# Signs of the first two down chunks prepared on GpSimd, and the down projection's passes in another order

## The edit

GpSimd, after it has issued the transfers of `up`, turns the first 512 columns of `gq` and, once all transfers have landed, of `uq` into -1, 0 or 1 in f16 (`signs_only`: a maximum with -1 and a minimum with 1, two `ft` at a time), and multiplies them in place, chunk by chunk. VectorE takes its signs for chunks 0 and 1 from there and no longer makes them. TensorE's `down` does all passes with the high part of 128 tokens and then those with the low part, and waits for the low part only ahead of these. The fillers ahead of the down projection go from 20 to 12.

```diff
@@ -28,6 +28,7 @@
 HALF = N // 2
 LAST_C = B - 2
 FIRST_C = 3
+POOL_C = 2
 OC = TT * P
 SCALE = HD ** -0.5
 LN_EPS = 1e-5
@@ -36,7 +37,7 @@
 TINY = 1e-12
 SIG_STEPS = 65536.0
 WARM_START, WARM_FIRST, WARM_XQ, WARM_GATE = 20, 10, 35, 16
-BUSY_UP, BUSY_GATED, BUSY_PRODUCT, BUSY_TILE, BUSY_DOWN = 10, 8, 52, 9, 20
+BUSY_UP, BUSY_GATED, BUSY_PRODUCT, BUSY_TILE, BUSY_DOWN = 10, 8, 52, 9, 12
 SIGN_BIT, ONE16 = -0x8000, 0x3C00
 MASKED = -1e30
 MASK_FLOOR = -1e29
@@ -201,7 +202,7 @@
             red_in_done red_ready
             gate_ready gate_done gmax_done g_scaled gq_done gq_abs_done up_ready up_done sig_done rq_done h_done
             u_scaled h_scaled u_sign_in uq_abs_done hq_done o_done o_scaled
-            oq_done x_done sign_done signed_done oh_done ol_done oq_first oq_second signed_first oh_first ol_first x_first sign_first down_ready ys_done x_stored y_added0 y_added1 y_added2 y_added3 ys_last y_last scale_done""".split()
+            oq_done x_done sign_done signed_done oh_done ol_done oq_first oq_second signed_first oh_first ol_first g_sign_done down_ready ys_done x_stored y_added0 y_added1 y_added2 y_added3 ys_last y_last scale_done""".split()
         s = {n: sem(n) for n in names}
         x_in = [s[f"x_in{k}"] for k in range(4)]
         ctx_in_done = [s["ctx_in0"], s["ctx_in1"]]
@@ -383,6 +384,25 @@
             up_signs(3)
             up_signs(5)
 
+            early = slice(0, POOL_C * OC)
+
+            def signs_only(a, thirds):
+                for k in thirds:
+                    fts = slice(2 * k, 2 * k + 2)
+                    last = pool.tensor_scalar(a[:, fts, early].bitcast(f16), a[:, fts, early], -1.0, 1.0, ALU.max, ALU.min)
+                return last
+
+            signs_only(gq, range(FT // 2)).then_inc(s["g_sign_done"], 1)
+            pool.wait_ge(s["u_sign_in"], 16 * FT)
+            signs_only(uq, range(FT // 2)).then_inc(s["g_sign_done"], 1)
+            pool.wait_ge(s["g_sign_done"], 2)
+            for c in range(POOL_C):
+                cols = slice(c * OC, (c + 1) * OC)
+                for k in range(FT // 2):
+                    fts = slice(2 * k, 2 * k + 2)
+                    last = pool.tensor_tensor(gq[:, fts, cols].bitcast(f16), gq[:, fts, cols].bitcast(f16), uq[:, fts, cols].bitcast(f16), ALU.mult)
+                last.then_inc(s["sign_done"], 1)
+
             pool.wait_ge(s["x_stored"], 16 * LAST_C)
             for c in range(LAST_C):
                 pool.wait_ge(s["ys_done"], c + 1)
@@ -640,10 +660,10 @@
                 for _ in range(n):
                     pe.matmul(bank[4], ident16[:, :], wdT[0][:, 0:TT, :].rearrange("p f n -> p (f n)"), start=True, stop=True)
 
-            def passes(dst, pairs, start=True):
+            def passes(dst, pairs, start=True, stop=True):
 
                 for n, (w, r) in enumerate(pairs):
-                    mm = pe.matmul(dst, w, r, start=start and n == 0, stop=n == len(pairs) - 1)
+                    mm = pe.matmul(dst, w, r, start=start and n == 0, stop=stop and n == len(pairs) - 1)
                 return mm
 
             PASSES = ((0, 0), (0, 1), (1, 0))
@@ -918,15 +938,20 @@
 
             def down(c):
                 if c:
-                    pe.wait_ge(s["ol_done"], c + 1)
+                    pe.wait_ge(s["oh_done"], c + 1)
                 if c >= 4:
                     pe.wait_ge(s["ys_done"], c - 3)
                 for tt in range(TT):
                     if c == 0:
+                        pe.wait_ge(s["oh_first"], tt + 1)
+                    cols = slice(c * OC + tt * P, c * OC + (tt + 1) * P)
+                    passes(y_ps[c % 4][:, tt, :], [(o16[0][:, ft, cols], wdT[e][:, ft, :]) for ft in range(FT) for e in range(2)], stop=False)
+                    if c == 0:
                         pe.wait_ge(s["ol_first"], tt + 1)
-                    cols = slice(c * OC + tt * P, c * OC + (tt + 1) * P)
-                    passes(y_ps[c % 4][:, tt, :], [(o16[a][:, ft, cols], wdT[e][:, ft, :])
-                                                   for ft in range(FT) for a, e in PASSES]).then_inc(s["down_ready"], 1)
+                    elif tt == 0:
+                        pe.wait_ge(s["ol_done"], c + 1)
+                    passes(y_ps[c % 4][:, tt, :], [(o16[1][:, ft, cols], wdT[0][:, ft, :]) for ft in range(FT)], start=False) \
+                        .then_inc(s["down_ready"], 1)
 
             for c in range(B):
                 down(c)
@@ -1281,31 +1306,19 @@
 
             def sign(c, k):
 
-                dve.wait_ge(s["x_done"], c + 1)
+                dve.wait_ge(s["x_done"], c - POOL_C + 1)
                 dve.tensor_scalar(o_sign[k], o_sign[k], SIGN_BIT, ONE16, ALU.bitwise_and, ALU.bitwise_or).then_inc(s["sign_done"], 1)
 
-            def first_half_bits(tt):
-
-                cols = slice(tt * P, (tt + 1) * P)
-                dve.wait_ge(s["u_sign_in"], 16 * FT)
-                dve.tensor_tensor(o_sign[0][:, :, cols], gq[:, :, cols], uq[:, :, cols], ALU.bitwise_xor).then_inc(s["x_first"], 1)
-
-            def first_half_sign(tt):
-
-                cols = slice(tt * P, (tt + 1) * P)
-                dve.wait_ge(s["x_first"], tt + 1)
-                dve.tensor_scalar(o_sign[0][:, :, cols], o_sign[0][:, :, cols], SIGN_BIT, ONE16, ALU.bitwise_and, ALU.bitwise_or) \
-                    .then_inc(s["sign_first"], 1)
-
             dve.wait_ge(s["o_done"], FT)
-            scale_of(reduce_all(4, row_max[:, :], lambda: first_half_bits(0)), SHUQ, SO, IO)
+            scale_of(reduce_all(4, row_max[:, :]), SHUQ, SO, IO)
             dve.tensor_tensor(FO, SHU, IO, ALU.mult).then_inc(s["o_scaled"], 1)
             dve.tensor_tensor(SOT, SO, tanh_g[:, 1:2], ALU.mult).then_inc(s["scale_done"], 1)
 
             def signed(c, k):
                 dve.wait_ge(s["oq_done"], c + 1)
                 dve.wait_ge(s["sign_done"], c + 1)
-                dve.tensor_tensor(o_sign[k], oq[k], o_sign[k].bitcast(f16), ALU.mult).then_inc(s["signed_done"], 1)
+                one = gq[:, :, c * OC:(c + 1) * OC] if c < POOL_C else o_sign[k]
+                dve.tensor_tensor(o_sign[k], oq[k], one.bitcast(f16), ALU.mult).then_inc(s["signed_done"], 1)
 
             def low_product(c, k):
 
@@ -1334,8 +1347,8 @@
 
                 cols = slice(tt * P, (tt + 1) * P)
                 dve.wait_ge(s[("oq_first", "oq_second")[tt]], 1)
-                dve.wait_ge(s["sign_first"], tt + 1)
-                dve.tensor_tensor(o_sign[0][:, :, cols], oq[0][:, :, cols], o_sign[0][:, :, cols].bitcast(f16), ALU.mult).then_inc(s["signed_first"], 1)
+                dve.wait_ge(s["sign_done"], 1)
+                dve.tensor_tensor(o_sign[0][:, :, cols], oq[0][:, :, cols], gq[:, :, cols].bitcast(f16), ALU.mult).then_inc(s["signed_first"], 1)
                 dve.wait_ge(s["signed_first"], tt + 1)
                 dve.tensor_copy(o16[0][:, :, cols], o_sign[0][:, :, cols]).then_inc(s["oh_first"], 1)
                 dve.wait_ge(s["oh_first"], tt + 1)
@@ -1350,15 +1363,10 @@
 
             dve.wait_ge(s["o_scaled"], 1)
             dve.tensor_scalar(oq[0][:, :, 0:P], g_sb[:, :, 0:P], FO, None, ALU.mult).then_inc(s["oq_first"], 1)
-            first_half_sign(0)
             signed_first(0)
-            first_half_bits(1)
-            first_half_sign(1)
             signed_first(1)
-            for name in ("x_done", "sign_done", "signed_done", "oh_done", "ol_done"):
+            for name in ("signed_done", "oh_done", "ol_done"):
                 dve.sem_inc(s[name], 1)
-            sign_bits(1, 1)
-            sign(1, 1)
             all_by_vector(1)
             dve.wait_ge(s["ol_first"], TT)
             sign_bits(2, 0)
```

## The computation

```
up = act_qdq(x @ lpbq_dequant(w_up).T)
gate = act_qdq(x @ lpbq_dequant(w_gate).T)
sig = fixed_qdq_u16(jax.nn.sigmoid(gate))
gate = act_qdq(gate * sig)
o = act_qdq(gate * up)
return o @ lpbq_dequant(w_down).T
```

## Where the time went without the edit

| | |
|---|---|
| time, median of 3 runs (lowest, highest) | 282.19 us (281.68, 285.18) |
| the profiled execution: time, span | 281.54 us, 279.7 us |
| TensorE's granted clock, mean | 0.988 |
| busy: TensorE, VectorE, ScalarE, GpSimd | 250.7, 224.4, 190.0, 111.7 us |
| share of the chain that ended last: TensorE, VectorE, ScalarE | 49%, 24%, 17% |

### One profiled run, no edit

How to read it: one execution, slowest core, us unless ns; L and a number is a source line. 1 busy time by engine, 2 the same in 40 slices (tenths; PEclk the granted TensorE clock), 3 DMA queues, 4 the chain that set the end, 5 groups by cost and what they waited for, 6 DMA issues and landing times.

```text
span 279.7 us, 5084 instructions
## 1 busy us (share of the span) xinstructions
PE 250.7 (90%) x1862; PEld 174.2 (62%) x1862; DVE 224.4 (80%) x393; ACT 190.0 (68%) x340; POOL 111.7 (40%) x99
## 2 busy tenths in 40 slices
PE   4877989999999999886899999998987988977995
PEld 3756787879796979575555554443332433666884
DVE  2998998967777676887867564599999899999983
ACT  3458475889689967576266646999999991546730
POOL 3535250737993896111120740699602200001230
PEclk9999999999999999999999999999996899999999
DMA  7894101010100000000500000000000991001574
GB/s 246 254 375 142 40 1 40 0 37 0 37 1 0 1 0 0 1 2 31 197 0 2 0 0 0 4 0 0 0 0 11 202 213 28 0 0 16 72 98 118
DMA packets 10145, 15.17 MB, mean 54 GB/s; under 512 B 912, under 2 KB 6032, under 8 KB 10128
## 3 DMA queue, kind: packets, MB, share of 16 engines
q1 hardware_dynamic: 7856, 9.44, 10.1%
q0 software_dynamic: 1728, 4.72, 10.0%
q10 hardware_dynamic: 544, 0.79, 0.8%
HBM read 8.13 MB, written 3.67 MB: 42 GB/s over the span
## 4 chain that ended last, share of the span: by engine, by line
PE 49%; DVE 24%; ACT 17%; issue 6%; DMA 1%; POOL 1%; ACTq 0%; DVEq 0%; POOLq 0%
PE pair L646 19%; PE s_ps L646 14%; ACT xqT L586 4%; PE pair L664 4%; PE s_ps L691 3%; ACT prob L459 3%; PE pair L719 3%; ACT w_in L590 2%; ACT u_sb L575 2%; DVE smax L1021 2%; DVE g_sb L1274 2%; PE s_ps L686 2%; DVE stats L961 1%; PE pair L865 1%; ACT uq L581 1%
## 5 line engine op out<-in xcount | busy, mean ns | idle before, releaser
L646 PE MATMUL s_ps<-xqT,w_in 128*128 128x512 f16 (+1 forms) x240 | 54.2, 379 | 1.5 <-ACT u_sb L575 1.4
L646 PEld LDWEIGHTS s_ps<-xqT,w_in 128*128 128x128 f16 (+1 forms) x240 | 22.9, 98 | 29.3 <-issue 3.4
L459 ACT ACTIVATE prob<-s_ps,neg_max 128x256 f32<-128x256 f32 x64 | 29.6, 489 | 8.2 <-DVE neg_max L1025 8.2
L298 POOL TENSOR_TENSOR prob<-prob,inv_sum 128x1024 f32<-128x1024 f32 x14 | 26.8, 1920 | 12.7 <-DVE inv_sum L1030 12.7
L641 PE MATMUL pair<-wdT,ident 128*128 128x512 f16 x116 | 29.0, 407 | 2.7 <-DVE row_max L1274 1.8
L367 POOL TENSOR_SCALAR gq<-g_sb,f_gate,ones 128x1024 int16<-128x1024 f32 x12 | 23.1, 1940 | 12.9 <-DVE f_gate L1217 12.9
L389 POOL DMA_DIRECT2D out_x<-w_in x6 | 5.2, 871 | 49.0 <-DVE w_in L1321 49.0
L641 PEld LDWEIGHTS pair<-wdT,ident 128*128 128x128 f16 x116 | 11.8, 104 | 18.5 <-DVE row_max L1274 2.7
L318 POOL TENSOR_TENSOR w_nat<-w_nat,blk 128x1536 f32<-128x1536 f32 x6 | 16.7, 2787 | 8.7 <-DVE xq L1186 8.2
L1021 DVE TENSOR_REDUCE smax<-s_ps 128x4 f32<-128x1024 f32 x16 | 19.5, 1220 | 0.7
L305 POOL TENSOR_TENSOR rstd<-var_eps,minus_half 128x2 f32<-128x2 f32 x8 | 5.6, 696 | 33.3 <-DVE var_eps L983 33.3
(11 more groups left out here) (182 smaller groups left out, 614.9 us busy)
## 6 DMA issues: line engine op xcount, KB each, us to landing
uq<-u_sb POOLq DMA_DIRECT2D x6, 512.0 KB, 9.4
ctx_sb<-in_ctx SPq DMA_DIRECT2D x8, 256.0 KB, 3.9
out_x<-x_all SPq DMA_DIRECT2D x8, 256.0 KB, 3.0
out_x<-w_in POOLq DMA_DIRECT2D x6, 256.0 KB, 4.0
x_all<-in_x SPq DMA_DIRECT2D x1, 1024.0 KB, 10.2
w_nat<-in_L_ffn_w_gate SPq DMA_DIRECT2D x1, 768.0 KB, 11.9
w_nat<-in_L_ffn_w_up SPq DMA_DIRECT2D x1, 768.0 KB, 13.2
w_nat<-in_L_ffn_w_down SPq DMA_DIRECT2D x1, 768.0 KB, 13.0
```

The lines of the kernel that those rows point to most:

```text
L298: pool.tensor_tensor(prob[:, qt, :, :], prob[:, qt, :, :], inv_sum[:, qt * H:(qt + 1) * H].unsqueeze(2).to_broadcast([P, H, M]), ALU.mult) \
L459: last = act.activation(prob[:, qt, h, :], s_ps[qt][:, h, :], ACT.Exp, bias=neg_max[:, qt, h:h + 1], scale=SCALE, accum_out=psum_row[:, k: ...
L646: mm = pe.matmul(dst, w, r, start=start and n == 0, stop=n == len(pairs) - 1)
```

## Measured

The kernel now needs 3.2% more time.

The changed kernel takes 291.36 us (median of 4 runs, 291.25 to 291.66) against 282.16 us before (281.68 to 285.18): a ratio of 1.0323, 95% interval 1.028 to 1.0366. It is slower, by 9.2 us.

A forecast was written before the change was run, and what follows sets the result against it. Bound by VectorE's down-stage chain, the end moving with chunk 3's start: +2.7 us for late signs, -1.4 for high part first, net +1.3, plus about half a microsecond guessed; forecast 284.0 us, within 279.0 to 287.0.

The forecast's parts named there:

- Before the change VectorE's chain holds the down stage, and the start of chunk 3 sets the end: Down stage: VectorE makes each chunk's parts serially; TensorE idles before chunk 3, from 256.53 us runs almost without a gap.
- chunk 1's signs: VectorE's signed product of chunk 1 waits for GpSimd's signs until 246.8 instead of 244.16, 2.7 us later; chunks 2, 3 follow.
- High part first gives 1.4 us: TensorE at chunk 3: the high part is there at 255.12, 1.41 us before TensorE began it.
- GpSimd's signs of gq hide behind the transfers, and the last transfer lands at 232.3: GpSimd before the down stage: gq signs cost no time; last transfer issued at about 218.3 lands 14.0 us later.
- Three sign operations at 1.04 us, as the mask's: GpSimd after the last transfer: three operations of 1024 elements, priced like the mask's, 3.1 us, ending at 235.4.
- Six products at 1.9 us: GpSimd after the signs: six two-tensor products priced like the probabilities'; first chunk's signs at 241.1, second's at 246.8.
- The strongest case for the other side: GpSimd's 16-bit products take 1.04 us, second signs at 241.7, chunk 1 starts 2.4 us earlier; time 278.4 us.
- Half a microsecond for the engines disturbing each other and for TensorE's wait: Guessed addition for GpSimd and VectorE disturbing each other and TensorE, with fewer fillers, waiting longer before chunk 0.

## Review

### Why the prediction was wrong

The forecast was 284.0 us, within 279.0 to 287.0; the kernel took 291.36. The main cause is one kind of operation: the six max-and-min operations with which GpSimd makes the signs. Without them, with the six products (then of uq by itself), their wait for the transfers and the new order of passes kept, the kernel took 281.13 us instead of 291.36. They cost in two ways. They are long: 3.62 us for 1024 elements a partition by themselves and 4.5 to 4.6 us on average in this kernel, so that the first chunk's signs are there at 249.73 us, and VectorE waited 7.0 us for them. (Undisturbed they would have been there at 232.80 + 3 x 3.62 + 3 x 1.15 = 247.1, an estimate from these rows, still 8.6 us after VectorE's first signed product began before, 238.49.) And with the products behind them they keep GpSimd at work beside VectorE from 219 to 253 us, in which operations of both engines are longer: with VectorE making all signs itself, the passes in the new order, and GpSimd doing the same operations and products with results that VectorE never waits for, the kernel took 292.65 us, where it took 280.77 us without them. The two ways do not add up. By the estimate the wait alone makes VectorE's first signed product 8.6 us late, the company alone cost 11.9 us, and the changed kernel is 10.6 us behind the kernel with the new order of passes alone (291.36 - 280.77). So taking away one of them leaves much of the loss: with two multiplications in place of max and min VectorE waited only 1.1 us for the signs, and the kernel still took 286.94 us.

The Trainium skill ("GPSIMD Engine Reference", section "Engine selection") puts an elementwise add, multiply or max of one input on GpSimd at roughly line rate. The measurements agree for add and multiply (1.04 us for 1024 elements a partition, about one in a nanosecond) and differ for max (3.62 us, by itself at the end of the kernel); the measurement decides.

Point by point:

- *Before the change VectorE's chain holds the down stage, and the start of chunk 3 sets the end.* True of the kernel before; the new order of passes alone moved chunk 3 by 1.37 us and the span by 1.3. After the change it no longer holds: the first chunk's signs come so late that TensorE finds every later chunk ready, and the start of chunk 0 sets the end. The prediction let chunk 1's signs be the gate.
- *High part first gives 1.4 us.* Done alone it gave 1.3 us by the medians (280.77 against 282.06; interval of the ratio 0.9919 to 1.0008).
- *GpSimd's signs of gq hide behind the transfers, and the last transfer lands at 232.3.* The landing is right: the last transfer was issued at 218.43, and with 14.0 us that is 232.4. The hiding came out, all but 0.4 us, by luck of the sizes: these three operations took 13.84 us, where three at the mask's price would have taken 3.1, and ended at 232.8; GpSimd went on to uq at 232.80 without an idle moment. Nor were they free meanwhile: beside them and the ones on uq some of VectorE's operations grew; TensorE waited at 230 to 233.7 us and then ran its fillers at a granted clock of 0.50, and the matmul that transposes the maxima came behind them (the maxima, red_in, were written at 239.10, the matmul began at 240.40; before, at 236.11 and 236.17). The factor with which the down stage starts came 4.2 us late.
- *Three sign operations at 1.04 us, as the mask's.* Here the prediction failed. The term for the three operations on uq was 3.1 us and measured 13.47. The mask's operation has the same instruction name and size, but adds and multiplies. The row gave a price for that pair of operations, not for max and min. The effect: 232.80 + 13.47 + 0.08 + 3.38 = 249.73 for the first signs where 241.1 was forecast.
- *Six products at 1.9 us.* Mis-sized the other way: 1.15 us in a quiet stretch and 1.22 in the mean; the first three took 3.38 us and not 5.7. The strongest case for the other side priced a product at 1.04 us, which is near; but it too counted the sign operations at 3.1 us, and so the products did not decide.
- *Half a microsecond for the engines disturbing each other and for TensorE's wait.* A guess far too small, with no row behind it. The company alone made 11.9 us (292.65 - 280.77). In the changed kernel VectorE waits 7.0 us for the signs, and what it lost ahead of that wait is hidden there. What shows is that the first signs come at 249.73 and not at the 247.1 estimated for GpSimd undisturbed, 2.6 us; the time to the first high part, 249.82 to 252.46, 2.64 us where it was 0.95 before (0.56 + 0.36 and the gap); and 1.74 us of TensorE's first two chunks, begun at a granted clock of 0.50 after 9.26 us of idle time.

The Trainium skill says beforehand where to look ("GPSIMD Engine Reference", section "Specifications"): GpSimd shares its SBUF interfaces with VectorE, and they contend when VectorE's instruction has two SBUF inputs or runs in a 2-port mode. The trace agrees for the former in part: VectorE's product of the magnitudes of gate and up, with its two int16 inputs, took 2.29 us with GpSimd idle, and beside GpSimd's sign operations 3.11 to 3.12 us in two of six cases and 2.28 to 2.29 in the other four. No run here shows whether a 2-port mode is behind the operations of one input that grew, as the conversion from 0.36 to 1.19 us.

The trace of the kernel before already had both sides, so the half microsecond could have been replaced by rows. VectorE's earlier products of two inputs (`gated`) took 3.09 us twice while GpSimd was quantizing the gate and 2.29 us once it had stopped. And GpSimd's twelve operations there, two multiplications on the size of the sign operations, took 1.19 us at the least and 3.22 us at the most (ns, least, median and most):

```profile
L367 POOL TENSOR_SCALAR gq<-g_sb,f_gate,ones x12: 1191/1670/3221, 177.0 to 196.9; 128x1024 int16<-128x1024 f32 x12
```

Not settled: how the company's 11.9 us splits between the sign operations and the products beside VectorE; without the sign operations, but with the products, the kernel was at 281.13 us, but then GpSimd was also through by 242.6 us and not by 253.5. Nor is it known whether signs made on GpSimd by cheaper operations could gain anything: with two multiplications in place of max and min, which leave the signs out, the kernel was still slower than before.

### What to carry to other kernels

Price an operation on GpSimd by a row with the same operations, not only the same instruction, size and types: here a pair with a max cost 3.5 times a pair of multiplications (3.62 and 1.04 us). Work that is moved to GpSimd off the critical path is not free while VectorE is on that path: look up how long the operations of both engines take beside each other and alone, for the whole stretch in which both will run. When only the order of waits changes (high part first), the gain can be read off the gap between the part that is ready and the pass that waits: here 1.41 us in the trace before, and chunk 3 began 1.37 us earlier.

### What the runs showed of the hardware that was not expected

- On GpSimd a max together with a min or a multiplication takes 3.62 to 3.63 us for 128x1024 elements, from int16 or f32 into int16, f16 or f32; two multiplications or an addition and a multiplication take 1.04 us.
- Both engines lose beside each other. Two multiplications on GpSimd went from 1.04 us to between 2.43 and 3.07 us beside VectorE's magnitude products; VectorE's conversion to f16 of half a chunk went from 0.36 to 1.19 us beside GpSimd's products, and these from 1.15 us while VectorE waited to as much as 1.46.
- In one execution a VectorE operation on one element per partition took 3.08 us, as long as the three GpSimd operations that began with it and ran back to back; in the kernel before it took 0.16 us.
